# One attention kernel with AdaLN and a ternary feed-forward: the mixing of four softmax slots is dealt out anew among GpSimd, ScalarE, VectorE and TensorE

## The diff under test

GpSimd scales slots 0 and 1 only, waits for both, and adds slot 1 to slot 0. ScalarE scales slot 2 (a Copy with a per-row scale), behind the exponentials of steps 2, 4, 5 and 6 of the next head. VectorE adds slot 3 to slot 0 as before. TensorE transposes slots 0 and 2 and accumulates the two; before that it also waits for ScalarE's scaling. Per query tile of a head, GpSimd has two scalings and an addition instead of three scalings, ScalarE one instruction more, and TensorE 8 matmuls instead of 12.

```diff
--- before.py
+++ after.py
@@ -52,6 +52,7 @@
 TURNED_TAKEN, FOLD, FOLD_TAKEN = (3, 6), (3, 6), (4, 4)
 ADDS = {3: 0, 5: 1, 6: 2, 7: 3}
 SUMS = SLOTS - 1
+TURNED, SCALES = (0, SUMS - 1), {2: 0, 4: 1, 5: 2, 6: 3}
 TILES = H * STEPS
 RING = 3
 V1 = (H - 2) * DV
@@ -315,6 +316,8 @@
         ez_ready = sem("ez_ready")
         coef_ready = sem("coef_ready")
         scaled = sem("scaled")
+        slot_scaled = sem("slot_scaled")
+        third_scaled = sem("third_scaled")
         mixed = sem("mixed")
         xq_ready = sem("xq_ready")
         dve_chain = sem("dve_chain")
@@ -523,10 +526,13 @@
 
                 def scale_slots(rel, h, t):
 
-                    for s in range(SUMS):
-                        e = probs[:, h % 2, t, s, :]
-                        last = nc.gpsimd.tensor_scalar(e, e, coef[:, h % 2, t, s:s + 1], 1.0, ALU.mult, ALU.mult)
-                    last.then_inc(scaled, 1)
+                    n = QT * (H * (rel + i) + h) + t
+                    pair = [probs[:, h % 2, t, s, :] for s in range(2)]
+                    for s, e in enumerate(pair):
+                        nc.gpsimd.tensor_scalar(e, e, coef[:, h % 2, t, s:s + 1], 1.0, ALU.mult, ALU.mult
+                                                ).then_inc(slot_scaled, 1)
+                    pool.wait_ge(slot_scaled, 2 * n + 2)
+                    nc.gpsimd.tensor_tensor(pair[0], pair[0], pair[1], ALU.add).then_inc(scaled, 1)
 
                 def mask_queries(rel, h):
 
@@ -705,6 +711,13 @@
                                     bias=nmax[:, w % 2, t, s:s + 1],
                                     accum_out=den[:, w % 2, t, s:s + 1])
                             e.then_inc(exp_done, 1)
+                        rel, h = mixing(w - 1)
+                        if j in SCALES and (scores_ if rel == 0 else before):
+                            act.wait_ge(coef_ready, (i + rel) * H + (h + 1))
+                            third = probs[:, h % 2, SCALES[j], SUMS - 1, :]
+                            nc.scalar.activation(third, third, ACT.Copy, scale=coef[:, h % 2, SCALES[j], SUMS - 1:SUMS]
+                                                 ).then_inc(third_scaled, 1)
+                        if scores_:
                             if j == STEPS - 1:
                                 nc.scalar.activation(ez[:, w % 2], nmax[:, w % 2], ACT.Exp).then_inc(ez_ready, 1)
 
@@ -1104,10 +1117,11 @@
                     elif name == "AT":
                         t = item[2]
                         pe.wait_ge(mixed, b * (H * QT) + (n * QT + t + 1))
+                        pe.wait_ge(third_scaled, b * (H * QT) + (n * QT + t + 1))
                         for k in range(QT):
-                            for s in range(SUMS):
+                            for s in TURNED:
                                 last = mm(ps[:, P * k:P * (k + 1)], probs[:, n % 2, t, s, P * k:P * (k + 1)],
-                                          ident[:], s == 0, s == SUMS - 1, is_transpose=True)
+                                          ident[:], s == TURNED[0], s == TURNED[-1], is_transpose=True)
                     elif name == "PV":
 
                         taken(pe, i, kind, ("AT", 2 * n + 1, QT - 1, item[-1]))
```

## The computation

```python
mask = (rw != 0)
qe, ke, ve = qe * mask[..., None], ke * mask[..., None], ve * mask[..., None]
attn = softmax(einsum('rbqhd,rbkhd->rbhqk', qe, ke) / D ** 0.5, axis=-1)
o = einsum('rbhqk,rbkhd->rbqhd', attn, ve)
o = einsum('rbthd,rbth->bthd', o, rw)
```

## Baseline

| | before |
|---|---|
| time, median of 3 runs | 1403.42 us (1401.72 to 1405.18) |
| the profiled execution: time, span | 1401.76 us, 1399.9 us |
| TensorE (PE) busy | 1248.8 us, 89% |
| VectorE (DVE) busy | 1120.4 us, 80% |
| ScalarE (ACT) busy | 991.0 us, 71% |
| GpSimd (POOL) busy | 837.3 us, 60% |
| chain that ended last | PE 54%, DVE 26%, ACT 7%, POOL 5% |

### Its profile

How to read it: one execution, slowest core, us unless ns; L and a number is a source line. 1 busy time by engine, 2 the same in 40 slices (tenths; PEclk the granted TensorE clock), 3 DMA queues, 4 the chain that set the end, 5 groups by cost and what they waited for, 6 DMA issues and landing times.

```text
span 1399.9 us, 21675 instructions
## 1 busy us (share of the span) xinstructions
PE 1248.8 (89%) x7040; PEld 793.1 (57%) x7040; DVE 1120.4 (80%) x1728; ACT 991.0 (71%) x2644; POOL 837.3 (60%) x999
## 2 busy tenths in 40 slices
PE   4659989999989989998999989998999999998984
PEld 3226546655557556665556556575566656565563
DVE  0278898779987799878997799978998889879952
ACT  2149787867877777877777777886777777777850
POOL 0117558556755747675676558656675666668562
PEclk9668999999999999999999999999999999999997
DMA  5254426343343425442363334434263432633110
GB/s 163 65 134 114 127 71 155 96 107 92 97 129 100 109 79 136 120 112 82 86 156 102 94 98 129 121 86 121 68 163 85 103 94 77 152 99 106 39 34 19
DMA packets 99839, 144.26 MB, mean 103 GB/s; under 512 B 13064, under 2 KB 47752, under 8 KB 99728
## 3 DMA queue, kind: packets, MB, share of 16 engines
q1 hardware_dynamic: 99712, 142.86, 38.9%
q10 hardware_dynamic: 16, 0.02, 0.0%
HBM read 49.75 MB, written 9.19 MB: 42 GB/s over the span
## 4 chain that ended last, share of the span: by engine, by line
PE 54%; DVE 26%; ACT 7%; POOL 5%; issue 3%; DMA 3%; SPq 2%; POOLq 0%; ACTq 0%; DVEq 0%
PE aux L1003 41%; PE scores L1003 13%; DVE nmax L919 11%; ACT probs L703 5%; DVE probs L877 3%; POOL probs L528 3%; DMA M<-mask_rows 2%; POOL q4m L542 1%; DVE stats L792 1%; DVE gT L939 1%; SPq L414 1%; DVE gT L944 1%; DVE stage L959 1%; ACT AT L607 1%; DMA Wk<-wk 1%
## 5 line engine op out<-in xcount | busy, mean ns | idle before, releaser
L703 ACT ACTIVATE probs<-scores,nmax 128x512 f32<-128x512 f32 x1024 | 695.3, 692 | 188.5 <-DVE nmax L919 175.8
L528 POOL TENSOR_SCALAR probs<-probs,coef 128x512 f32<-128x512 f32 x768 | 572.0, 764 | 413.6 <-DVE coef L872 413.6
L919 DVE TENSOR_REDUCE nmax<-scores 128x2 f32<-128x1024 f32 x512 | 620.0, 1218 | 60.1 <-PE scores L1003 56.8
L1003 PE MATMUL aux<-ident,probs 128*128 128x128 f32 x3072 | 397.5, 281 | 25.4 <-ACT AT L607 22.8
L1003 PE MATMUL scores<-keys,queries 128*128 128x512 f32 x1024 | 392.0, 472 | 23.8 <-ACT probs L703 15.6
L1003 PEld LDWEIGHTS aux<-ident,probs 128*128 128x128 f32 x3072 | 344.0, 143 | 79.8 <-issue 38.4
L1003 PEld LDWEIGHTS scores<-keys,queries 128*128 128x128 f32 x1024 | 172.1, 195 | 158.3 <-issue 77.0
L877 DVE SCALAR_TENSOR_TENSOR probs<-probs,coef 128x512 f32<-128x512 f32 x256 | 232.8, 910 | 1.3 <-POOL probs L528 1.3
L542 POOL TENSOR_TENSOR q4m<-q,M 128x512 f32<-128x512 f32 x128 | 165.1, 1309 | 96.8 <-DMA M<-mask_rows 96.5
L703 ACT ACTIVATION_READ_ACCUMULATOR probs<-scores,nmax 128x1 f32 x1024 | 215.4, 210 | 0.0
L607 ACT ACTIVATE AT<-aux 128x512 f32<-128x512 f32 x256 | 153.7, 600 | 50.4 <-PE aux L1003 46.6
(11 more groups left out here) (127 smaller groups left out, 979.0 us busy)
## 6 DMA issues: line engine op xcount, KB each, us to landing
queries<-stage SPq DMA_DIRECT2D x512, 128.0 KB, 2.8
q<-q_rows SPq DMA_DIRECT2D x64, 256.0 KB
M<-mask_rows SPq DMA_DIRECT2D x128, 128.0 KB
keys<-kT SPq DMA_DIRECT2D x128, 128.0 KB, 2.6
xn<-x SPq DMA_DIRECT2D x8, 512.0 KB, 4.2
q_rows<-qT SPq DMA_DIRECT2D x8, 512.0 KB, 3.4
xs<-x SPq DMA_DIRECT2D x8, 512.0 KB, 9.3
out<-xh SPq DMA_DIRECT2D x8, 512.0 KB, 8.5
```

The lines of the kernel that those rows point to most:

```text
L528: last = nc.gpsimd.tensor_scalar(e, e, coef[:, h % 2, t, s:s + 1], 1.0, ALU.mult, ALU.mult)
L703: e = nc.scalar.activation(probs[:, w % 2, t, s, :], tile[:, n, :], ACT.Exp, bias=nmax[:, w % 2, t, s:s + 1], accum_out=den[:, w % 2, t, s ...
L919: nc.vector.tensor_reduce(nmax[:, w % 2, t, s0:s0 + 2], tile[:], X, ALU.max, negate=True).then_inc(nmax_ready, 1)
L1003: return nc.tensor.matmul(out_, lhs, rhs, start=start, stop=stop, **kw)
```

## Measured

The kernel now needs 3.0% more time.

The kernel after takes 1450.66 us (median; 1443.88 to 1454.95), the kernel before 1404.30 us in the same comparison: 1.030 times as long, with a 95% interval of 1.025 to 1.035. It is 46 us slower. The forecast was 1368 us.

What follows compares the result with a forecast made beforehand. TensorE was taken to bound the main loop, barely, at 18.8 us per 20 us. The maximum falling to 17.9 saves 60 us, less 25 given back, net 35: 1368 us, range 1332 to 1412.

Steps and rivals of the forecast that it cites:

- TensorE sets the pace: Main loop: TensorE bounds the time, but barely, busy 169.1 of 180 us against VectorE's 155.6 and ScalarE's 138.1.
- the largest of the three engines' sums falls from 18.8 to 17.9 us per 20 us: Main loop, roughly per head: TensorE drops from 18.8 to 16.8, leaving VectorE's 17.9 as maximum, ScalarE 17.7; 5% less.
- a flat 25 us: Part of the 60 us loop gain given back for slack in the ring and late GpSimd runs.
- the prediction's own rule: Main loop: time follows the maximum of TensorE's, VectorE's and ScalarE's busy sums per 20 us, before the give-back.
- 60 us for 0.9: Main loop: the maximum falling from 18.8 to 17.9 us per 20 us was taken as 60 us saved.
- net 35 us: Whole kernel: expected gain after giving back 25 of the 60 us saved over the loop.
- A third of the transposes is 130 us of TensorE: Mixing: a third of twelve transposes' 1.53 us, 0.51 us, over 256 query tiles; about 2 us per head saved.
- ScalarE: 600 ns each, 154 us: Added scaling of a slot: a 512-wide copy priced like the eviction, 256 times, 2.4 us per head.
- GpSimd's addition about 1.2 us; its run about 11 us per head, off the path in plain heads: Mixing: addition replaces a 764 ns scaling; run grows from 8.9 us, covered in plain heads by 7.57 us idle before it.
- 0.6 us more on VectorE per head by exclusion: VectorE's addition in the mixing: some stretched by 0.3 us because GpSimd's and VectorE's additions exclude each other.
- 1 to 3 us per entry by late sums: Per batch entry, where GpSimd also adds residuals: its longer run reaches VectorE's additions late, perhaps 1 to 3 us.
- The other side: Slower outcome, chance 0.18: VectorE waits for GpSimd in every head, over 2.5 us against TensorE's 2 saved; about 1425 us.

## Review

### Why the prediction was wrong

The change makes the kernel 3.0% slower (1450.66 against 1404.30 us), and the main cause is GpSimd's longer run through the mixing. TensorE's relief alone made the kernel 1.5% faster; ScalarE's scaling on top of it took 1.8%, and lengthening GpSimd's run on top of both took 2.7%. Taken the other way round, GpSimd's new work on top of the relief took 4.1% and ScalarE's scaling then 0.4%, which the intervals do not separate from nothing. An addition of 1344 ns took the place of a scaling of about 760 ns, 256 times, and GpSimd's work on the probabilities rose from 572 to 744 us. Four kernels isolate it, as ratios to the kernel before, with the quotient of the medians behind them:

| GpSimd's work per query tile (in each, TensorE turns two slots and ScalarE scales one) | its work in all, us | VectorE busy, us | its additions beside GpSimd's work, of 256 | ratio | of medians |
|---|---|---|---|---|---|
| three scalings | 580 | 1128.5 | 173 | 1.0035 | 1.002 |
| one scaling and the addition | 554 | 1142.2 | 176 | 1.007 | 1.007 |
| four scalings, no addition | 778 | 1166.2 | 235 | 1.019 | 1.024 |
| two scalings and the addition (after) | 744 | 1171.5 | 225 | 1.030 | 1.033 |

The time follows the length of GpSimd's run far more than the kind of its instruction: the two short runs lie at 1.00 to 1.01 and the two long ones at 1.02 to 1.03. Of the 2.7% between the first row and the last, 1.6% come with length alone (2.2% by the medians, and that run is 34 us longer than after). The rest, about 1%, may be the two-input addition or noise, since the intervals of the last two rows (1.012 to 1.027 and 1.025 to 1.035) overlap.

How the length reaches VectorE stands in two timelines. First GpSimd's and then VectorE's instructions of the kernel after (start us, duration us, engine, line, idle time before), where one batch entry ends and the next begins:

```profile
737.42 1.27 POOL L535 TENSOR_TENSOR probs<-probs 128x512 f32<-128x512 f32 x1
738.67 1.92 POOL L532 TENSOR_SCALAR probs<-probs,coef 128x512 f32<-128x512 f32 x2
740.68 1.27 POOL L535 TENSOR_TENSOR probs<-probs 128x512 f32<-128x512 f32 x1
741.91 2.72 POOL L548 TENSOR_TENSOR q4m<-q,M 128x512 f32<-128x512 f32 x2
746.76 1.44 POOL L532 TENSOR_SCALAR probs<-probs,coef 128x512 f32<-128x512 f32 x2 [2.13 <-DVE coef L885]
748.28 1.27 POOL L535 TENSOR_TENSOR probs<-probs 128x512 f32<-128x512 f32 x1
749.53 1.37 POOL L532 TENSOR_SCALAR probs<-probs,coef 128x512 f32<-128x512 f32 x2
750.98 1.59 POOL L535 TENSOR_TENSOR probs<-probs 128x512 f32<-128x512 f32 x1
```

```profile
738.73 1.17 DVE L890 SCALAR_TENSOR_TENSOR probs<-probs,coef 128x512 f32<-128x512 f32 x1 [0.40 <-POOL probs L535]
...
741.11 1.23 DVE L932 TENSOR_REDUCE nmax<-scores 128x2 f32<-128x1024 f32 x1
742.25 1.35 DVE L890 SCALAR_TENSOR_TENSOR probs<-probs,coef 128x512 f32<-128x512 f32 x1
...
750.31 1.12 DVE L890 SCALAR_TENSOR_TENSOR probs<-probs,coef 128x512 f32<-128x512 f32 x1
```

At 738.73 VectorE has waited 0.40 us for the sum. At 742.25 its addition, 0.74 us when alone (the median where no GpSimd instruction ran beside it), takes 1.35 us beside GpSimd's masking of queries. At 750.31 it takes 1.12 us beside a one-input scaling, and GpSimd's next addition then takes 1.59 us instead of 1.27. The row maximum, which reads the scores from PSUM, stays at 1.2 us beside any of them.

Over the whole kernel after, 223 of the 256 additions began while a GpSimd instruction ran and ended behind it: by 0.54 us (median) when it had one input and by 0.55 us when it had two, and never by less than 0.53 us. The Trainium skill says the same under "SBUF: two separate sides" in "SBUF — State Buffer": GpSimd and a VectorE instruction with two SBUF inputs share a port pair, and whoever comes first holds it for its whole instruction. The traces agree, for a one-input instruction on GpSimd as for one with two.

So what counts is how much of GpSimd's activity lies beside VectorE's additions: 172 of the 256 overlapped some GpSimd instruction before, 225 after, and in the table this number goes up with the length of the run and not with the kind of instruction. The slack shrank as well: the mean time from GpSimd's last instruction on the last query tile of a head to VectorE's addition fell from 4.9 to 2.5 us over the six middle batch entries (5.0 with one scaling and the addition, 1.8 with four scalings).

The steps of the prediction, one by one:

- **TensorE sets the pace, and the largest of the three engines' sums falls from 18.8 to 17.9 us per 20 us.** This is the step that failed. Relief at the largest sum was taken at its full size, and load on the others as free up to that size, less a flat 25 us. With TensorE's transposes cut alone and nothing added anywhere, the kernel took 0.985 of before: 22 us in 1409. By the prediction's own rule the largest sum would have fallen from 18.8 to VectorE's 17.3, which at its 60 us for 0.9 is 100 us; the kernel gained less than even the net 35 us expected with every load on. And the loads were not free. ScalarE's scaling on top of the cut, with three scalings on GpSimd as before, brought the ratio from 0.985 to 1.0035 (1.8%), although ScalarE rose only from 71% to 80% busy. GpSimd's longer run then took 2.7%, with GpSimd at 69%.
- **A third of the transposes is 130 us of TensorE.** A block of twelve took 1.53 us and a block of eight takes 1.09 us (both also the medians of all 256), so 0.44 x 256 = 113 us were removed. In the profile of the kernel with the cut alone, TensorE's busy time fell by only 67 us and its idle time rose by 54, which left 14 us of that execution. The other 46 us of busy time came back, by this estimate through the clock: by the mean granted clocks of 0.956 and 0.925 over the two spans, at two levels of 1.2 and 2.4 GHz, the time at 1.2 GHz went from 123 to 208 us, and 85 more microseconds at half clock cost about 42 if TensorE works through all of them.
- **ScalarE: 600 ns each, 154 us.** It took 750 ns, 192 us of single durations, of which 142 us show as busy time of the engine, since its instructions overlap. The copy reads its scale per row. The Trainium skill, "What ACT_TABLE_LOAD costs" in "ScalarE: Activation LUTs", puts about 93 ns on each such operand. By an estimate from that figure it would be part of the 150 ns between this copy and the bank's; no run here isolates it.
- **GpSimd's addition about 1.2 us; its run about 11 us per head, off the path in plain heads.** The addition took 1.34 us and the run 11.6 (744 us over 64 heads). Heads are measured here from the first row maximum of one to that of the next, as means over the six middle batch entries. Plain heads did shorten: the second and third of a batch entry went from 19.3 and 19.0 to 18.6 and 18.4 us. The addition's price falls on the fourth to the seventh: with a scaling in its place they took 21.7, 23.5, 20.5 and 19.6 us, with it 23.1, 24.4, 21.5 and 20.8. That is 4.5 us per entry, 36 us over eight, of the 39 us between the two kernels. In three of these four GpSimd has other work between two query tiles: it adds the residual, normalises, or masks queries. TensorE's wait for the masked queries rose from 16.6 us before to 25.0 after, and it goes with the length of the run: 17.0 and 10.7 us with the two short runs, 24.5 with four scalings. The first head went from 19.5 to 21.4 us, but it took 21.0 with the scaling in place of the addition too, so that part is not the addition's.
- **0.6 us more on VectorE per head by exclusion, 1 to 3 us per entry by late sums.** Both were about right: 51 us of busy time over 64 heads is 0.8 (0.7 against the kernel with a scaling in the addition's place), and 15.6 us of waits over 8 entries is 2.0. They were set against a gain that was not there.
- **The other side: VectorE waits over 2.5 us per head, about 1425 us.** The named mechanism is the one that ruled. Its size on VectorE was smaller, about 1 us per head (0.8 busy and 0.24 waiting), and the time was still higher than 1425 us, since TensorE's gain was so small and ScalarE's scaling had a price.

The clock is a companion and not the main cause: with TensorE's 12 transposes put back into the kernel after, the time at 1.2 GHz fell from between 225 and 262 us to between 140 and 202 us (four executions each), and yet the kernel rose to 1.055 of before. What stays open is how the cost of the late and stretched additions divides between VectorE's own time and the clock that falls while TensorE waits; no run held the clock fixed. The share of the clock need not be small: from the kernel with three scalings on GpSimd to the kernel after, the mean time at 1.2 GHz went from 198 to 242 us, and 44 us at half clock cost up to 22 of the 39 us between them. Nor did a run separate the three ways in which the longer run reaches the others: additions held beside it, sums that come late, and masked queries that come late. Also open is why ScalarE's scaling costs 1.8% beside a short GpSimd run and next to nothing beside the long one (1.026 without it, 1.030 with it); that the two waits overlap was not tested.

### What to carry to other kernels

When several engines feed each other in a ring and three of them are above 70% busy, price a move of work by running the relief alone first: here it was worth 1.5%, less than the 2.7% that GpSimd's longer run took. An engine with idle time before its part of a chain still has a latency, so a longer run on it eats the slack of whoever takes the result in order. Keep elementwise work on GpSimd short where VectorE reads two SBUF operands beside it.

### What the runs showed of the hardware

Two things were not expected. GpSimd's one-input scalings of SBUF data stretch VectorE's two-input instruction as well: with four scalings and no addition it averaged 1093 ns, with one scaling and the addition 996, alone 743. It ends 0.54 to 0.55 us behind the GpSimd instruction that it met, whichever kind that is. And with less work on TensorE its granted clock fell so far that, by the estimate above, a good part of the saving came back as slower matmuls: 67 us less busy time for 113 us of work removed, mean clock 0.956 down to 0.925.
